# Placing set-up work and early products inside a 64-step recurrence: GpSimd behind named steps' h, VectorE in other steps, TensorE in another order

### What is the reference?

```python
def step(carry, x_t):
    h, c, attn = carry
    inp = jnp.concatenate([x_t, attn], axis=-1)
    gates = inp @ W_ih.T + b_ih + h @ W_hh.T + b_hh
    i, f, g, o = jnp.split(gates, 4, axis=-1)
    c = jax.nn.sigmoid(f) * c + jax.nn.sigmoid(i) * jnp.tanh(g)
    h = jax.nn.sigmoid(o) * jnp.tanh(c)
    attn_out = attend(h)      # softmax over 64 keys, then tanh([ctx, h] @ Wout.T + b_out)
    return ((h, c, attn_out), attn_out)
# layer 1 ffn: argmax of 8 experts (silu(x@gate) * (x@up) @ down) plus one shared expert
logits = x_ @ router.T; onehot = jax.nn.one_hot(jnp.argmax(logits, axis=-1), 8)
# layer 2: gated linear attention with normaliser and head norm; ffn with rounded weights and a 3-tap convolution
# layer 3: attention at 5 sampled keys per query with a length mask; top-2 mixture of 8 experts
x = x + layer(_layernorm(x))  # eight times
```

### What does the change do?

GpSimd's set-up gets waits for h of given steps: the mixer's pick matrices for steps 7 to 10, the masked keys (L1367) for steps 14 and 15, the sampled attention's set-up (from L1784) for steps 36 to 40. VectorE's mask lengths move from slot 47 to 40 and its weight sums from slots 59 and 62 to 62 and 65. The x and h products of steps 16 and 32 move from their places in the step before to behind its context products, and the wait for the norm moves with them. In the mixer the first up product moves ahead of the wait for the routing weights, and each expert's weight is spread and multiplied in one slot later, ahead of its gate product. No arithmetic changes.

```diff
--- before.py
+++ after.py
@@ -779,6 +779,14 @@
                 mm = nc.tensor.matmul(g[32 * j:32 * j + B], l_ones16[:, :], l_bias16[:, cut(j, 128)], start=False, stop=t == 0)
...
 
+        PART_AT = {RANGE_0[part][0]: part for part in (1, 2)}
+
+        def l_gates_h(t):
+
+            g = gates_of(t)
+            for j in range(4):
+                nc.tensor.matmul(g[32 * j:32 * j + B], l_h, w_h[:, j, :], start=False, stop=False)
+
         def l_fill(count):
...
             for _ in range(count):
@@ -792,7 +800,8 @@
                     if j == 0:
...
                 mm.then_inc(l_gates_ready, 1)
-            if t + 1 < T:
+            part = PART_AT.get(t + 1)
+            if t + 1 < T and part is None:
                 l_gates_x(t + 1)
...
             for j in range(4):
@@ -806,10 +815,8 @@
             for b in range(B):
...
             mm.then_inc(l_hp_ready, 1)
-            if t + 1 < T:
-                g = gates_of(t + 1)
-                for j in range(4):
-                    nc.tensor.matmul(g[32 * j:32 * j + B], l_h, w_h[:, j, :], start=False, stop=False)
+            if t + 1 < T and part is None:
+                l_gates_h(t + 1)
             meanwhile(3 * t + 1)
...
                 mm = nc.tensor.matmul(total[32 * j:32 * j + B], v["rowsel"], l_sum[:, :], start=True, stop=True)
@@ -823,6 +830,10 @@
                     if k == j == 0:
...
             mm.then_inc(l_ctx_ready, 1)
+            if part is not None:
+                pe.wait_ge(ln_done, 2 * part + 3)
+                l_gates_x(t + 1)
+                l_gates_h(t + 1)
             if pending(3 * t + 2):
...
                 if 3 * t + 2 in SHORT:
@@ -883,8 +894,15 @@
         m_l = sb("m_l", [128, 2, PAIRS])
...
 
+        PICKED_BEHIND = {(1, 0): 8, (1, 6): 9, (2, 4): 10}
+
+        def behind_h(pool, t):
+
+            pool.wait_ge(l_h_ready, t + 1)
+
         def mx_picks_gpsimd(pool):
 
+            behind_h(pool, 7)
             pick3 = mx_pick[PICK_PARTS]
...
             nc.gpsimd.tensor_copy(mx_pick[1][:, :, :], spread(ident[0:E, 0:E], 2, 128)).then_inc(mx_picked, 1)
@@ -892,6 +910,8 @@
             pstep(pool, nc.gpsimd.tensor_copy(pick3[:, :, :], spread(ident[0:rows, 0:E], 2, 128)))
...
                 for e in range(0, E, 2):
+                    if (part, e) in PICKED_BEHIND:
+                        behind_h(pool, PICKED_BEHIND[part, e])
                     pstep(pool, nc.gpsimd.tensor_tensor(pick3[:, e:e + 2, :], pick3[:, e:e + 2, :], spread(ident[0:rows, E * part + e:E * part + e + 2], 2, 128), ALU.add))
...
 
@@ -1206,15 +1226,14 @@
 
...
             yield u["up0"]
+            up(0)
             pe.wait_ge(mx_weights, 1)
...
             mm.then_inc(mx_turned, 1)
-            up(0)
             for i in range(1, len(ITEMS)):
                 yield u["gate", i]
-                if i == 1:
-                    spread_weight(0)
+                spread_weight(i - 1)
                 gate(i)
...
                     down(i - 1, 0)
@@ -1224,8 +1243,6 @@
                 down(i - 1, 1)
...
                 up(i)
-                if i + 1 < len(ITEMS):
-                    spread_weight(i)
             yield u["last"]
...
                 down(len(ITEMS) - 1, k)
@@ -1265,16 +1282,15 @@
             yield u["up0"]
...
             product(0)
-            yield u["gate", 1]
-            weigh(1)
-            hidden(0)
             for i in range(1, len(ITEMS)):
+                yield u["gate", i]
+                weigh(i)
+                if i == 1:
+                    hidden(0)
                 yield u["product", i]
...
                 hidden(i)
-                if i + 1 < len(ITEMS):
-                    weigh(i + 1)
             yield u["add"]
...
             xs = x_bt[:, :, a0:a1]
@@ -1363,6 +1379,7 @@
 
...
             for i in range(PAIRS):
+                behind_h(pool, 14 + i)
                 for h in range(NH):
...
 
@@ -1781,14 +1798,18 @@
         D7_TABLE = 2 * 2
...
         def d7_setup_gpsimd(pool):
+            behind_h(pool, 36)
             pstep(pool, nc.gpsimd.tensor_copy(d7_fold[:, :], ident[0:ROWS, cut(0, NK * HH)]))
...
             for k in range(NK):
+                if k in (2, 4):
+                    behind_h(pool, 36 + k // 2)
                 nc.gpsimd.tensor_copy(d7_sel[:, k, :, :], spread(d7_fold[:, k:NK * HH:NK], 2, T)).then_inc(d7_sel_ready, 1)
...
                 pool.wait_ge(ready, 1)
+                behind_h(pool, 39 + s)
                 for g in range(2):
...
                     nc.gpsimd.tensor_scalar(d7_kvb[half, :, :, g, s, :], rows[half].rearrange("p b (x g d) -> p b x g d", g=2, d=HD)[:, :, :, g, :],
@@ -2156,13 +2177,13 @@
                 d7_pre_tensor(pe, which, half)
...
         def prepare_vector(dve):
-            yield 47
+            yield 40
             d7_lengths(dve)
...
             for k in range(2):
-                yield 59 + 3 * k
+                yield 62 + 3 * k
                 b6_weight_sums(dve, k)
...
             l5_pre_vector(dve)
@@ -2290,9 +2311,6 @@
             l_gates_x(0).then_inc(l_gates_ready, 1)
...
             for t in range(T):
-                for part in (1, 2):
-                    if t + 1 == RANGE_0[part][0]:
-                        pe.wait_ge(ln_done, 2 * part + 3)
                 l_step_tensor(pe, t, meanwhile, pending)
...
```

### Where does the old version spend its time?

The page is one execution under the profiler, slowest core; times in us unless marked ns, Lnnn a source line. Parts: engine busy times, 40 slices in busy tenths (PEclk is TensorE's granted clock), DMA queues, the critical chain, the costliest instruction groups (busy, mean ns, idle before and its releaser), DMA issues.

```text
span 487.5 us, 16772 instructions; the slowest of 8 cores (478.9 to 487.5 us)
## 1 busy us (share of the span) xinstructions
PE 387.5 (79%) x7033; PEld 256.5 (53%) x7033; DVE 268.8 (55%) x1054; ACT 160.6 (33%) x594; POOL 57.1 (12%) x183
## 2 busy tenths in 40 slices
PE   5667888797788888899988987886798766774897
PEld 4555454353445455566655544444687644452475
DVE  0533745546665666667765565674264446355754
ACT  2044342322543332333332233343215243251311
POOL 1460107040011010520012002000100000000000
PEclk9766988867999997879998689996579555877999
DMA  4500433233320000000000000000000000000000
GB/s 127 177 2 23 113 107 102 86 84 100 83 71 3 1 3 3 3 2 3 3 4 3 1 3 3 3 2 2 2 0 3 0 3 1 0 3 1 1 2 11
DMA packets 4107, 13.94 MB, mean 29 GB/s; under 512 B 576, under 2 KB 704, under 8 KB 4032
## 3 DMA queue, kind: packets, MB, share of 16 engines
q1 hardware_dynamic: 4032, 12.87, 9.2%
HBM read 12.73 MB, written 0.13 MB: 26 GB/s over the span
## 4 chain that ended last, share of the span: by engine, by line
PE 50%; DVE 26%; ACT 15%; issue 8%; DMA 1%; POOL 0%; POOLq 0%; DVEq 0%
PE ps L785 6%; PE ps L791 5%; PE ps L802 4%; PE ps L822 4%; ACT l_p L856 4%; DVE l_uv L836 3%; DVE l_pt L845 3%; ACT l_tt L852 3%; DVE l_ct L838 2%; DVE l_nmax L843 2%; ACT l_tc L854 2%; DVE l_tt L837 2%; DVE l_hm L841 2%; PE ps L306 2%; PE ps L1054 2%
## 5 line engine op out<-in xcount | busy, mean ns | idle before, releaser
L785 PE MATMUL ps<-l_fill 128*128 128x384 bf16 x243 | 62.1, 374 | 0.5
L802 PE MATMUL ps<-l_cq,l_hm 128*4 128x64 f32 x512 | 20.2, 234 | 24.6 <-DVE l_hm L841 24.2
L856 ACT ACTIVATE l_p<-ps,l_nmax 128x65 f32<-128x65 f32 x64 | 20.3, 317 | 53.4 <-DVE l_nmax L843 53.1
L836 DVE SCALAR_TENSOR_TENSOR l_uv<-l_tt 128x64 f32<-128x64 f32 x64 | 16.0, 250 | 36.1 <-ACT l_tt L852 36.1
L785 PEld LDWEIGHTS ps<-l_fill 128*128 128x128 bf16 x243 | 21.9, 107 | 21.1 <-issue 12.2
L852 ACT ACTIVATE l_tt<-ps 128x96 f32<-128x96 f32 x64 | 16.1, 251 | 45.4 <-PE ps L791 45.3
L859 ACT ACTIVATE l_y<-ps,l_rcp 128x32 f32<-128x32 f32 x64 | 18.4, 288 | 38.3 <-PE ps L822 37.5
L791 PE MATMUL ps<-pack_lstm,l_attn 128*4 128x128 f32 x504 | 27.6, 295 | 2.9 <-DVE l_attn L848 1.3
L777 PE MATMUL ps<-pack_lstm,xn 128*4 128x128 f32 x512 | 28.8, 302 | 0.3 <-DVE xn L193 0.3
L807 PE MATMUL ps<-pack_lstm,l_hm 128*32 128x128 f32 x512 | 29.1, 303 | 0.0
L844 DVE TENSOR_TENSOR l_ch<-l_cw,ps 128x256 f32<-128x256 f32 x64 | 27.0, 422 | 2.7 <-PE ps L807 2.6
(11 more groups left out here) (397 smaller groups left out, 843.7 us busy)
## 6 DMA issues: line engine op xcount, KB each, us to landing
pack_moe<-in_moe SPq DMA_DIRECT2D x16, 433.0 KB, 3.5
pack_mid<-in_mid SPq DMA_DIRECT2D x2, 485.5 KB, 4.5
pack_mid<-in_mid SPq DMA_DIRECT2D x2, 485.0 KB, 4.0
pack_lstm<-in_lstm SPq DMA_DIRECT2D x1, 832.0 KB, 6.5
pack_setup<-in_setup SPq DMA_DIRECT2D x1, 802.5 KB, 5.6
pack_keys<-in_keys SPq DMA_DIRECT2D x1, 528.0 KB, 6.3
pack_attn<-in_attn SPq DMA_DIRECT2D x1, 520.5 KB, 7.2
pack_first<-in_first SPq DMA_DIRECT2D x1, 448.0 KB, 4.3
```

Source lines behind the costliest of these rows:

```text
L785: nc.tensor.matmul(ps[:, SC, 128:128 + FILL], l_fill16[:, 0:128], l_fill16[:, 0:FILL], start=True, stop=True)
L802: mm = nc.tensor.matmul(score[32 * j:32 * j + B, 0:T], l_hm[:, cut(j, B)], l_cq[:, cut(j, T)], start=False, stop=True)
L836: nc.vector.scalar_tensor_tensor(l_uv[:, :, :], l_tt[:, 0:2, :], 1.0, l_tt[:, 2:5:2, :], ALU.add, ALU.mult).wait_op(l_tanh_ready, t + 1, G ...
L856: nc.scalar.activation(l_p[:, :], score, ACT.Exp, bias=l_nmax[:, :], accum_out=l_sum[:, :]).wait_op(l_max_ready, t + 1, GE).then_inc(l_exp ...
```

### What were the times without the change?

| | |
|---|---|
| median of 3 runs | 493.04 us (489.57 to 493.07) |
| profiled execution, its own time | 489.02 us |
| its span, slowest core (6) | 487.5 us |
| spans of the cores | 478.9 to 487.5 us |
| granted TensorE clock, by core | 0.831 to 0.851 |
| busy PE / DVE / ACT / POOL | 387.5 / 268.8 / 160.6 / 57.1 us |
| chain that ended last | PE 50%, DVE 26%, ACT 15%, issue 8% |
| attended output (L848), first and last of 64 | 46.3 and 334.2 us |

### What did the forecast say?

The 64 serial steps, handed between TensorE, ScalarE and VectorE, were taken to bound the kernel's first two thirds. Gains of 2.4, 0.7, 0.5 and small items made 3.6 us, plus 0.2 for the clock: 489.2 us, range 484.8 to 493.2.

### What happened to the run time?

Run time went down by 1.5%.

| | before | after |
|---|---|---|
| median of 5 runs | 492.98 us (489.57 to 493.07) | 483.20 us (482.28 to 486.03) |
| ratio, 95% interval | | 0.9853 [0.9814, 0.9891] |
| profiled execution, own time | 489.02 us | 482.28 us |
| spans of the cores | 478.9 to 487.5 us | 476.2 to 480.8 us |
| busy PE / DVE / ACT / POOL, slowest core | 387.5 / 268.8 / 160.6 / 57.1 us | 382.2 / 265.5 / 161.1 / 57.2 us |

What follows compares the result with a forecast made beforehand.

Steps and rivals of the forecast that it cites:

- the clock: Whole kernel: 0.2 us to spare, added to the 3.6 us summed from the single parts.
- Stretched operations of VectorE: In the serial steps, L836 twice and L841 take 0.44, 1.20 and 0.41 us too long during GpSimd's set-up; 2.4 us won.
- a neighbour: Beside the third stretched operation, L841: 0.3 us more won, on top of 2.1 us from the three rows.
- The mixer's first up products ahead of the wait for the routing weights: Step 36: made between late weights and gates, VectorE idle 1.41 us; free when moved ahead of the wait, 0.7 us won.
- The spread of each expert's weight one slot later: Eight steps lasting 4.34 instead of 4.27 us: the spread leaves the place between up and gates, 0.5 us won.
- x and h products of steps 16 and 32 moved behind the context products: Step 31's 0.34 us wait goes, but twelve products run between context and gates; net nothing to 0.3 us lost, likewise step 16.
- the way to a slower kernel: x and h products at lower clock, GpSimd's pieces meeting VectorE's mixer operations: 5 us lost, about 495.0 us; slower given 0.08.
- VectorE's mask lengths and weight sums in other slots: VectorE's pieces moved to other slots: worth 0.2 us at most.

### Why was the prediction right on the direction, and short on the size?

The forecast was 489.2 us, 3.8 us off (3.6 from the parts and 0.2 for the clock), in a range of 484.8 to 493.2. The measured ratio of 0.9853 makes 485.8 us, 7.2 us off; the measured median itself is 483.20 us. The direction was right, and the size half of what came. Faster by over 1%, which came, had been given 0.35, less than the 0.57 for a change within 1%. That the error was not larger is partly luck: the clock gave more than was forecast and the moved x and h products took more, and the two errors have opposite signs.

**The main cause.** TensorE's granted clock in steps 35 and 36. Before, two things left TensorE idle in step 35 and at the start of step 36: GpSimd's set-up of the sampled attention stretched VectorE's operations on the way to h, and h and the mixer's routing came late; and TensorE waited for the routing weights with its next products, which did not need them, queued behind that wait. On core 1 TensorE was busy for 3.20 of the 5.34 us of step 35, the granted clock went from 1.00 down to 0.50 (from 2.4 to 1.2 GHz), and step 36 took 7.46 us in the median of the cores. After, the clock is 1.00 on every core and the two steps take 8.83 instead of 12.80 us. GpSimd's waits for h of steps 36 to 40 and the mixer's new order, put alone into the kernel before, gave 8.84. That the clock carried about half of it was shown by eight products that compute nothing, put into the idle places of the kernel before: step 36 fell from 7.46 to 5.39 us though only work was added, and the kernel took 0.9950 [0.9915, 0.9986] of its time. The two steps then took 10.73 us, so of the 3.97 us 2.07 are the low clock's and 1.9 the cost of the set-up and of the order at full clock. The same 1.9 comes out of single cores at full clock: 1.2 us with only the set-up's late waits taken back, 0.73 with only the old order.

The forecast had read one core only, the slowest (6), and there the low clock was on view, before the change (the line under the heading of columns is step 35, the next one step 36):

```profile
core 6: us, PE busy (x) PEld busy (x) DVE busy (x) ACT busy (x) POOL busy (x), PEclk, DMA share, GB/s
202.87:208.77 5.90, 5.18 (x84) 3.19 (x84) 3.87 (x17) 1.99 (x9) 5.46 (x9) 0.50 0.01 3
208.77:215.17 6.40, 6.40 (x92) 4.52 (x92) 3.64 (x16) 1.63 (x7) 1.97 (x3) 0.68 0.00 0
```

These two steps last 12.30 us, 3.8 more than two undisturbed ones of 4.27, and the forecast priced 1.4 of it. This core is also the exception: its clock fell 0.26 us before step 35 began, where those of the other seven fell 4.0 us or more into step 35 or at most 0.7 us into step 36. What made it fall there so early is not shown.

**Stretched operations of VectorE: their length right, their price too small.** Forecast: 2.4 us, from single operations that took 0.44, 1.20 and 0.41 us too long while GpSimd's set-up ran, and 0.3 for a neighbour. Measured over eight cores: 2.47 us per core before and 0.06 after. But the set-up cost more than the forecast's 0.7 us in steps 35 and 36: with only its late waits taken back from the changed kernel, cores at full clock took 0.91 us longer in step 35 and 0.29 in step 36. The Trainium skill, page "SBUF — State Buffer", section "SBUF: two separate sides", says that VectorE and GpSimd share one pair of ports as an exclusive lock, which an operation of VectorE with two SBUF inputs takes against one of GpSimd that reads SBUF. The traces agree: what was stretched were L836, L837 and L841, which read two SBUF operands each, while the transpose between them (L839) took its usual 0.17 us at 201.30 us on core 1, with GpSimd in the middle of its casts.

**The mixer's first up products ahead of the wait for the routing weights: right at full clock, and too small in the kernel.** Forecast: 0.7 us. With the old order put back into the changed kernel, cores at full clock took 5.14 instead of 4.41 us for step 36, 0.73 more. But no core of the kernel before had full clock in that step. On a core with a mean clock of 0.57 in that step the same products took 7.47 us, and what the order and the set-up's late waits were worth together was 3.97 us and not 1.4.

**The spread of each expert's weight one slot later: right.** Forecast 0.5 us; steps 37 to 43 went from 30.38 to 29.87, and back to 30.37 with the old order.

**The clock: the step that failed.** The forecast gave it 0.2 us, in a sum made of what single waits and operations took too long. In step 36 alone it was 2.07 us by the added useless products (7.47 - 5.14 = 2.3 between two cores of one execution with the old order). In the early steps it was at work too: GpSimd's early waits alone took 3.55 us off steps 7 to 30, where the forecast had 0.44 + 1.20 for them; the rest came mainly from steps 10 and 15, in which none of those operations had been stretched and whose granted clock rose from 0.74 and 0.65 to 1.00 (the medians of the cores).

**x and h products of steps 16 and 32 moved behind the context products: direction right, size wrong.** Forecast: net nothing to 0.3 us lost, with 5 us at the low clock as part of the way to a slower kernel. With these products alone put back to their old places in the changed kernel, 1.46 us less were measured in steps 7 to 30 and 0.80 in steps 31 and 32, 2.3 in all, about 2 with the scatter of such readings. The time of the kernel, measured once, did not fall with it (486.65 us against 483.20). In step 32 twelve products and three fillers stood ahead of the gates, which started 1.36 us after the attended output was ready (core 1: 182.98 against 181.62 us), at a granted clock of 0.50.

**VectorE's mask lengths and weight sums in other slots: too small.** Forecast 0.2 us at most; alone in the kernel before they gave 0.65 in steps 16 and 20, and 1.5 to 2.1 in steps 7 to 30 with what the clock added, where step 15 ran at a granted clock of 0.90 instead of 0.65.

**What does not add up.** Each part alone, or undone, gives -3.97 and -0.51 (GpSimd's waits for steps 36 to 40 with the mixer's order), -3.55 (GpSimd's waits for steps 7 to 15), -2.07 (VectorE) and +2.26 (x and h): -7.8 us, and the steps lost 5.6. The early parts overlap: the waits alone gave 3.55 us, but undone in the changed kernel only 0.7 came back. That both work on the same fall of the clock is likely, as each alone raised the granted clock of step 15, from 0.65 to 1.00 and to 0.90, but it is not shown. How the 3.2 us of steps 7 to 30 divide between them is not settled. Nor is the difference between 5.6 us in the steps and 7.2 us in the kernel. The median core took 484.4 us over 13 later runs of the kernel before and 478.9 over 5 after, 5.5 less, and the slowest core lay 5.8 us above the median one before and 5.1 after. The last microsecond lies in the runs of the kernel before: the five beside the changed kernel had a median of 492.98 us, the 13 later ones of 490.33. And in the two profiled executions the median core's span fell only from 481.2 to 479.1 us, since it took 151.0 us behind step 63 before and 152.7 after, and began later. No run touched any of that. Nor did one settle whether the clock kept in steps 35 and 36 is paid for later: over all kernels, cores that kept it took 90.05 us for steps 44 to 63 and the others 88.89.

### What carries over to other kernels?

Price a wait of TensorE twice: once for itself, and once for what follows it at half clock (here 1.9 and 2.07 us). Read more than the slowest core: here it was the one whose clock fell at another place than on the seven others. In a chain whose steps have gaps of about a microsecond, read the granted clock step by step and core by core before summing durations, and put products that do not need the awaited value ahead of the wait; where there are none, filler in the gap may pay, but read the clock to the end of the chain, since a fall that is avoided at one place can come elsewhere: here step 36 won 2.07 us by fillers and steps 44 to 63 lost 1.75 in the same execution. Start set-up work of GpSimd right behind the last operation of VectorE that reads two SBUF operands, in pieces shorter than the way to the next one. And products moved behind the last ones of a step push the fillers behind them into the chain: taking the fillers out where work is put in should help, which no run here tried.

### What did the runs show of the hardware that was not expected?

- The granted clock fell in step 35 of the kernel before without a long gap. TensorE's waits there were 0.93 us for h, 0.35 for the exponential and 0.81 for the weights (core 1), and it was busy for 3.20 of 5.34 us. The fall came 4.03 us into the step, 0.5 us before the last of the three waits began. Busy for 4.68 of 5.34 us, it kept 1.00 on that core.
- A fallen clock outlasts the idle time ahead of it. In step 36 TensorE was busy for 7.45 of 7.47 us at a clock of 0.50 (core 1).
- Cores that run the same program differ. In one execution, with the mixer's order undone, step 36 took 5.14 us on three cores, 6.19 on two and 7.42 to 7.47 on three, with clocks of 1.00, 0.72 and 0.54 to 0.57. With the set-up's late waits and the new order alone in the kernel before, seven cores kept full clock and the eighth fell to 0.50 in step 35, so the new arrangement makes the fall rarer and does not rule it out.
